# Hot tables padded to 128 partitions, a new order for the first and the last unit, and half of every eviction moved to VectorE

## The chip, the cores and the metric

One core of a Trainium2 chip runs the whole kernel. The metric is the device time of one launch in microseconds (us). Engines are named as in the profile: PE is TensorE's matmul, PEld its weight load, DVE is VectorE, ACT is ScalarE, POOL is GpSimd, SP is SyncE. A q behind a name (SPq) is the engine's queue, which issues transfers.

## The reference, cut to what matters

A recommendation tower for 2048 samples. For every sample 26 rows of 128 numbers are fetched from 26 tables, all 351 pairwise dot products of the 27 vectors (dense and 26 fetched) are taken, and a small network is run on them.

```python
e = stack([tbl_f[ids[:, f]] for f in range(26)], axis=1)       # 2048 x 26 x 128
combined = concatenate([dense[:, None, :], e], axis=1)         # 2048 x 27 x 128
inter = einsum('bfd,bgd->bfg', combined, combined)             # gram matrix of each sample
z = concatenate([dense, inter[:, iu0, iu1]], axis=1)           # upper triangle, 351 values
h = concatenate([z, dense], axis=1)                            # 607 values
h = maximum(h @ W_top1 + b_top1, 0)                            # 607 x 512
h = maximum(h @ W_top2 + b_top2, 0)                            # 512 x 256
y = h @ W_top3                                                 # 256 x 1
```

Ten of the tables ("hot") have 1000 rows, 16 ("cold") have between 1000 and 125000.

## The kernel before, in words

The samples are cut into 16 tiles of 128, and two tiles (even, odd) make a unit: there are 8 units, numbered 0 to 7. Every engine has one program, written out by hand, and the engines meet only at semaphores (`wait_ge`, `then_inc`). The order of the calls in each engine's program is the schedule.

In a unit u TensorE does the following.

- **Look-ups of the ten hot tables** (`look_up(u, h)`, L339). A table lies in SBUF on 125 partitions of 8 rows. `spread_indices` (L326) lays the indices of two tables over the partitions in PSUM (`s_ps`), VectorE makes from them a one-hot matrix (`one_hot`, L517), and 16 matmuls multiply it with the low and the high part of the table into `l_ps`. There are two one-hot buffers, so one-hot n waits until look-up n-2 is done. ScalarE copies a pair of results to `xT` (`copy_hot`, L669).
- **Turns of the cold features** (`turn(t, r)`, L351): GpSimd has gathered the rows of a tile into `emb` with one indirect DMA for each feature (L299), in five runs a tile; TensorE transposes a run into the one bank `t_ps`, ScalarE copies it to `xT` (`copy_cold`, L679). Each fill of `t_ps` waits until the fill before it is emptied.
- **Gram matrices** (`gram(t, c)`, L369): four chunks a tile, 16 matmuls each, into `g_ps[c % 2]`. A chunk has four quadrants of 32 partitions that are copied to `zg` (`copy_gram`, ACT L690, DVE L534). `dve_parts` says which quadrants VectorE takes: 2 and 3, but none of the chunks 0 and 1 of the odd tile, where ScalarE takes all four. `gram` of chunk n waits for the copies of chunk n-2.
- **z**: VectorE packs a tile (`pack`: transpose L541, copy L546), TensorE turns it (`turn_z`, L377), ScalarE and VectorE cut it in a high and a low part (`copy_z` L699, `cut_z` L554).
- **Layers**: `layer(u, i)` is chunk i of a unit's layers, i = 0 to 3 the first layer, 4 and 5 the second, 6 the last. Each product is three matmuls (L381 to L383) on high and low parts. The output lies in `h_ps`, so that a chunk waits until ScalarE has taken the one before (L716, L717, L721); VectorE makes the low part (`cut_h`, L566). They run one or two units late, between the look-ups: in unit u, chunk 4 of unit u-2 (`layer(u - 2, M1)`) stands between the look-up of table 1 and `turn(even, 1)`.

GpSimd's gathers run ahead, held back by `keep_pace`: in unit 0 by `looked_up`, later by `gram_done` and `looked_up`. SyncE loads the ten hot tables (L252), each 500 KB, then the weights once eight tables are looked up. In unit 0 each table is also cut: ScalarE writes the high part (`table_part`, L657), VectorE the low part (`cut_table`, L521), and look-up h waits for `table_cut` of table h. VectorE does one-hot 0, cut 0, one-hot 1, cut 1, and then one-hot h, cut h.

At the end (`last_first_layer`) TensorE finishes all layers of unit 6, then does the dense part of unit 7's first layer, turns the last z, and does unit 7's layers one after the other.

## Time and profile before

| what | value |
|---|---|
| median of 3 runs | 469.08 us (467.02 to 470.16) |
| time of the profiled execution | 467.5 us |
| its span (first to last instruction) | 465.7 us |
| mean granted TensorE clock, of full speed | 0.972 |
| PE busy | 404.9 us, 87% of the span |
| DVE busy | 299.2 us, 64% |
| POOL busy | 249.2 us, 54% |
| ACT busy | 189.1 us, 41% |

Busy times are averages over parts of the kernel with different limits: the loading of unit 0, seven units that look alike, and the end. The start of a unit is the start of its first look-up: 78.6 us for unit 1, 287.1 us for unit 6.

### The profile page before, as it was taken

To read this page: it belongs to the slowest core of one execution; us is meant where nothing else is said; L and a number is where in the kernel's file an instruction comes from. 1 tells how busy PE (TensorE), PEld (TensorE's weight loads), DVE (VectorE), ACT (ScalarE), POOL (GpSimd) and SP (SyncE) were. 2 spreads that over 40 slices of the span, in tenths; PEclk is the share of its full clock that TensorE was granted. 3 is DMA by queue.
4 is the path that set the end of the run, shared out by engine and by line. 5 is a ranking of instruction groups with operands and counts; after the bars stand their busy time and mean duration, and the time that the engine had idled before them with its cause. 6 is when DMAs were issued, how large, how long until landed. Compare 5 with 4: busy or idle time off the path is not lost.

```text
span 465.7 us, 8172 instructions
## 1 busy us (share of the span) xinstructions
PE 404.9 (87%) x3344; PEld 391.5 (84%) x3344; DVE 299.2 (64%) x290; ACT 189.1 (41%) x411; POOL 249.2 (54%) x263
## 2 busy tenths in 40 slices
PE   0677599799889999899899999899889999899975
PEld 0667488689889998789889998799889998799974
DVE  6677646987478755767478755776476755863431
ACT  1242254525523354324533354334523364234623
POOL 6555655665656555555656565555655565554000
PEclk9977889999999999999999999999998999999999
DMA  5444811111111111111111111111111111111000
GB/s 134 138 151 151 231 42 41 52 42 46 46 46 41 44 42 46 38 39 50 41 53 38 43 47 45 42 41 46 46 46 33 41 46 42 41 39 42 1 1 1
DMA packets 13616, 25.58 MB, mean 55 GB/s; under 512 B 4846, under 2 KB 7614, under 8 KB 13580
## 3 DMA queue, kind: packets, MB, share of 16 engines
q0 software_dynamic: 8192, 16.79, 14.1%
q1 hardware_dynamic: 5292, 8.27, 5.4%
q8 instruction: 27, 0.44, 0.4%
q14 instruction: 9, 0.07, 0.0%
q10 hardware_dynamic: 96, 0.00, 0.0%
HBM read 25.04 MB, written 0.01 MB: 54 GB/s over the span
## 4 chain that ended last, share of the span: by engine, by line
PE 71%; ACT 8%; another core or an unknown queue 6%; SPq 6%; DMA 5%; issue 3%; DVE 0%; ACTq 0%
PE l_ps L339 26%; PE g_ps L369 23%; DMA stage<-in_tbl 5%; SPq L252 5%; PE t_ps L351 5%; PE h_ps L381 4%; PE h_ps L382 4%; PE h_ps L383 4%; ACT zg L690 3%; ACT xT L679 2%; PE t_ps L377 1%; PE s_ps L326 1%; PE h_ps L424 1%; ACT h L721 1%
## 5 line engine op out<-in xcount | busy, mean ns | idle before, releaser
L299 POOL DMA_INDIRECT emb<-in_tbl,idx x256 | 248.4, 970 | 177.5 <-issue 61.2
L517 DVE TENSOR_TENSOR onehot<-s_ps,row_of 125x2048 fp32r<-125x2048 f32 x80 | 180.9, 2286 | 37.9 <-PE s_ps L326 30.2
L369 PE MATMUL g_ps<-xT 128*123 128x108 f32 x1024 | 120.0, 272 | 9.7 <-ACT zg L690 7.0
L369 PEld LDWEIGHTS g_ps<-xT 128*123 128x123 f32 x1024 | 115.1, 188 | 12.1 <-ACT zg L690 8.3
L339 PE MATMUL l_ps<-onehot,hot_low 125*128 125x256 f32 x640 | 98.2, 298 | 15.7 <-DVE hot_low L521 9.5
L339 PEld LDWEIGHTS l_ps<-onehot,hot_low 125*128 125x128 f32 x640 | 84.4, 196 | 19.3 <-DVE hot_low L521 8.8
L339 PE MATMUL l_ps<-onehot,hot_high 125*128 125x256 f32 x640 | 94.0, 292 | 0.0
L339 PEld LDWEIGHTS l_ps<-onehot,hot_high 125*128 125x128 f32 x640 | 86.6, 200 | 0.0
L690 ACT COPY zg<-g_ps 27x216 f32<-27x216 f32 x160 | 52.7, 329 | 56.4 <-PE g_ps L369 54.6
L669 ACT COPY xT<-l_ps 128x512 f32<-128x512 f32 x40 | 31.8, 795 | 91.9 <-PE l_ps L339 73.5
L534 DVE COPY zg<-g_ps 27x216 f32<-27x216 f32 x96 | 36.9, 384 | 49.6 <-PE g_ps L369 48.8
L679 ACT COPY xT<-t_ps 128x384 f32<-128x384 f32 (+1 forms) x80 | 48.2, 603 | 17.8 <-PE t_ps L351 16.9
L351 PE MATMUL t_ps<-ident,emb 128*128 128x128 f32 x272 | 44.1, 278 | 2.5 <-issue 1.4
L566 DVE TENSOR_TENSOR h_low<-h,h_high 128x256 fp32r<-128x256 f32 x32 | 13.6, 424 | 38.5 <-issue 22.2
L351 PEld LDWEIGHTS t_ps<-ident,emb 128*128 128x128 f32 x272 | 32.8, 146 | 3.3 <-ACT xT L679 1.7
L381 PE MATMUL h_ps<-z_high,wz_low 128*128 128x256 f32 (+1 forms) x112 | 33.9, 303 | 1.1 <-ACT y_sb L725 1.1
L541 DVE STREAM_TRANSPOSE zf<-zg 128x864 f32<-128x864 f32 x16 | 30.6, 1911 | 2.0 <-DVE zg L534 0.5
L382 PE MATMUL h_ps<-z_low,wz_high 128*128 128x256 f32 (+1 forms) x112 | 31.6, 282 | 0.0
L383 PE MATMUL h_ps<-z_high,wz_high 128*128 128x256 f32 (+1 forms) x112 | 31.5, 282 | 0.0
L326 PE MATMUL s_ps<-hot_idx,ident 80*128 80x256 f16 x80 | 16.5, 290 | 12.6 <-DVE onehot L517 8.5
L716 ACT ACTIVATE h_high<-h_ps,small_s 128x256 fp32r<-128x256 f32 x28 | 13.3, 475 | 25.5 <-PE h_ps L383 19.2
L657 ACT CAST hot_high<-stage 125x1024 fp32r<-125x1024 f32 x10 | 10.4, 1045 | 32.1 <-DMA stage<-in_tbl 32.1
(49 smaller groups left out, 298.5 us busy)
## 6 DMA issues: line engine op xcount, KB each, us to landing
stage<-in_tbl SPq DMA_DIRECT2D x10, 500.0 KB
emb<-in_tbl,idx POOLq DMA_INDIRECT x256
emb<-in_r_dense_features SPq DMA_DIRECT2D x16, 64.0 KB
wz<-in_W_pairs SPq DMA_DIRECT2D x1, 512.0 KB
w2s<-in_W_top SPq DMA_DIRECT2D x1, 512.0 KB
wz<-in_W_dense SPq DMA_DIRECT2D x1, 256.0 KB
wd<-in_W_dense SPq DMA_DIRECT2D x1, 256.0 KB
wz<-in_W_pairs SPq DMA_DIRECT2D x1, 216.0 KB
```

The costliest lines, as they stand in the source:

```text
L299: pool.indirect_dma_start(emb[:, t % 2, place, :], None, tables[f][:, :], bass.IndirectOffsetOnAxis(ap=idx[:, t, f:f + 1], axis=0)).then_i ...
L339: last = pe.matmul(l_ps[:, h % 2, :], part[:, h, P * k:P * (k + 1)], onehot[(NH * u + h) % ONEHOTS][:, k, :], start=(part is hot_low and k ...
L351: last = pe.transpose(bank[:, n, :], emb[:, t % 2, place, :], ident[:])
L369: last = pe.matmul(g_ps[c % 2][0:TALL, i, 0:WIDE], four.rearrange("d s f -> d (s f)")[:, 0:TALL], four[:, :, 0:FEATS], start=True, stop=True)
L381: pe.matmul(out, w_low, x_high, start=start, stop=False)
L382: pe.matmul(out, w_high, x_low, start=False, stop=False)
L383: return pe.matmul(out, w_high, x_high, start=False, stop=stop)
L517: dve.tensor_tensor(onehot[n % ONEHOTS][:], here, rows, ALU.is_equal).then_inc(onehot_ready, 1)
L534: last = dve.tensor_copy(*gram_out(t, j, c))
L669: act.copy(xT[:, :, :, place:place + 2], l_ps[:].rearrange("d h (a s) -> d a s h", a=2)).then_inc(hot_out, 1)
L679: act.copy(xT[:, t % 2, :, places[0]:places[-1] + 1], t_ps[:, 0:len(places), :].rearrange("d f s -> d s f")).then_inc(emptied, 1)
L690: last = act.copy(*gram_out(t, j, c))
```

## The change

1. **Tables on 128 partitions.** The host pads each hot table to 1024 rows and stacks the ten; `stage`, `hot_low`, `hot_high`, `onehot` and `row_of` have 128 partitions instead of 125. Eight rows lie on a partition as before.
2. **Unit 0.** VectorE does one-hots 0 and 1 first, then cuts 0, 1 and 2, and then cuts table h+1 behind one-hot h. ScalarE does the high parts of tables 0 to 3 first and each later one two or more places earlier. The zeroing of `xT`'s pads (two memsets, L580) goes from VectorE to GpSimd.
3. **Evictions.** VectorE takes quadrants 2 and 3 of every chunk. On VectorE `pack(even)` stands between `copy_gram(odd, 0)` and `copy_gram(odd, 1)`; before, it stood ahead of `copy_gram(odd, 2)`, with no copies of the odd tile's first two chunks on VectorE.
4. **turn(even, 1) ahead of layer(u-2, 4)**, on TensorE and, as `copy_cold(even, 1)`, on ScalarE.
5. **The end.** Chunk 5 and the last layer of unit 6 go between the parts of unit 7; the two layers of unit 7 are interleaved, with the second layer's sums in banks of their own (`l_ps`, `s_ps`).

```diff
-        with nc.sbuf_tensor("stage", [HOT_P, NH, HOT_ROWS * D], F32) as stage:
+        with nc.sbuf_tensor("stage", [P, NH, HOT_ROWS * D], F32) as stage:
         def dve_parts(t, c):
-            return () if t % 2 and c < 2 else (2, 3)
+            return (2, 3)
         def hidden_place(u, i):
-            if u == UNITS - 1 and i < M1:
+            if u < UNITS - 1:
+                return h_ps[:, 0:UNIT]
+            if i < M1:
                 return g_ps[i // 2][:, 4 * (i % 2):4 * (i % 2) + 2, :].rearrange("m a s -> m (a s)")
-            return h_ps[:, 0:UNIT]
+            return (l_ps, s_ps)[i - M1][:, 0, :]
...
+            for a in range(2):
+                last = pool.memset(xT[:, a, :, FEATS:ROWS], 0.0)
+            last.then_inc(pads_zero, 1)
...
+            def last_second_part(k):
+                pe.wait_ge(h_cut, M1 * (UNITS - 1) + k + 1)
+                for i in range(M2):
+                    last = second_chunk(UNITS - 1, i, k, k == 0, k == M1 - 1)
+                    if k == M1 - 1:
+                        last.then_inc(h_done, 1)
+            def last_layers():
+                layer(UNITS - 2, M1)
                 pe.wait_ge(out_act, CHUNKS * TILES)
                 pe.wait_ge(out_dve, dve_chunks(TILES - 1, CHUNKS - 1))
                 pe.wait_ge(dense_cut, UNITS)
                 for i in range(M1):
-                    hidden_chunk(u, i, PQ, True, False)
+                    hidden_chunk(UNITS - 1, i, PQ, True, False)
                 turn_z(TILES - 1)
+                layer(UNITS - 2, M1 + 1)
                 pe.wait_ge(z_cut, TILES)
+                last_first_part(0)
+                last_first_part(1)
+                last_second_part(0)
+                last_first_part(2)
+                last_second_part(1)
+                last_first_part(3)
+                last_second_part(2)
+                layer(UNITS - 2, M1 + M2)
+                last_second_part(3)
+                layer(UNITS - 1, M1 + M2)
...
                 look_up(u, 1)
+                turn(even, 1)
                 if u >= 2:
                     layer(u - 2, M1)
-                turn(even, 1)
...
             one_hot(0, 0)
+            one_hot(0, 1)
             dve.memset(zc[:, PAIR_ROWS:], 0.0)
-            for a in range(2):
-                last = dve.memset(xT[:, a, :, FEATS:ROWS], 0.0)
-            last.then_inc(pads_zero, 1)
-            cut_table(0)
-            one_hot(0, 1)
-            cut_table(1)
+            for h in range(3):
+                cut_table(h)
...
                 copy_gram(even, 3)
+                copy_gram(odd, 0)
                 pack(even)
+                copy_gram(odd, 1)
                 copy_gram(odd, 2)
...
+            for h in range(4):
+                table_part(h)
...
+                copy_cold(even, 1)
                 if u >= 2:
                     layer(u - 2, M1)
-                copy_cold(even, 1)
...
+            layer(UNITS - 2, M1)
+            copy_z(TILES - 1)
+            layer(UNITS - 2, M1 + 1)
+            for i in range(M1):
+                layer(UNITS - 1, i)
+            layer(UNITS - 2, M1 + M2)
             for i in range(M1, LAYERS):
-                layer(UNITS - 2, i)
-            copy_z(TILES - 1)
-            for i in range(LAYERS):
                 layer(UNITS - 1, i)
...
+    laid["hot_tables"] = _np.stack([
+        _np.pad(laid[f"tbl_{f}"], ((0, P * HOT_ROWS - laid[f"tbl_{f}"].shape[0]), (0, 0))) for f in HOT])
```

`last_first_part(i)` is the loop over the three z chunks of chunk i of the first layer, which stood in `last_first_layer`; `second_chunk` is the three matmuls of the second layer for one k.

## Rows read from the trace of the kernel before

**Rows 1.** Busy time by stretch: us, then each engine; PEclk, DMA share, GB/s last.
```profile
27.00:45.00 18.00, 13.73 (x76) 12.28 (x76) 13.34 (x9) 6.83 (x8) 9.38 (x10) 0.72 0.43 149
48.00:54.00 6.00, 2.54 (x18) 2.08 (x18) 3.50 (x3) 2.10 (x3) 4.37 (x5) 1.00 1.00 268
235.30:287.10 51.80, 48.98 (x420) 47.67 (x419) 34.86 (x33) 21.98 (x49) 30.59 (x32) 1.00 0.17 44
```

**Rows 2.** Who waited for whom: us in total, times, longest us.
```profile
PE t_ps L377 <- ACT xT L679: 11.6, 6, 2.1
PE g_ps L369 <- ACT zg L690: 7.0, 7, 1.0
```

**Rows 3.** The one-hots' group: count | busy us, mean ns | idle before, releasers.
```profile
L517 DVE TENSOR_TENSOR onehot<-s_ps,row_of 125x2048 fp32r<-125x2048 f32 x80 | 180.9, 2286 | 37.9 <-PE s_ps L326 30.2 <-PE l_ps L339 5.3 <-issue 1.5
```

**Rows 4.** Timeline of unit 0: start us, us, engine, line, [idle before <-releaser].
```profile
3.78 1.25 POOL L299 DMA_INDIRECT emb<-in_tbl,idx  x1 [2.30 <-DMA idx<-in_ids]
4.80 2.29 DVE L517 TENSOR_TENSOR onehot<-s_ps,row_of 125x2048 fp32r<-125x2048 f32 x1 [0.78 <-PE s_ps L326]
...
13.47 2.06 PE L339 MATMUL l_ps<-onehot,hot_low 125*128 125x256 f32 x8
...
15.32 1.66 PE L339 MATMUL l_ps<-onehot,hot_high 125*128 125x256 f32 x8
...
52.56 1.04 ACT L657 CAST hot_high<-stage 125x1024 fp32r<-125x1024 f32 x1 [3.50 <-DMA stage<-in_tbl]
...
53.64 1.23 DVE L521 TENSOR_TENSOR hot_low<-stage,hot_high 125x1024 fp32r<-125x1024 f32 x1 [2.50 <-ACT hot_high L657]
53.96 1.73 POOL L299 DMA_INDIRECT emb<-in_tbl,idx  x1 [0.30 <-issue]
...
54.92 2.08 PE L339 MATMUL l_ps<-onehot,hot_low 125*128 125x256 f32 x8 [3.33 <-DVE hot_low L521]
...
56.80 1.91 PE L339 MATMUL l_ps<-onehot,hot_high 125*128 125x256 f32 x8
```

**Rows 5.** Timeline of unit 5's gram chunks, from the even tile's third.
```profile
278.07 0.78 DVE L534 COPY zg<-g_ps 27x216 f32<-27x216 f32 x2 [0.19 <-PE g_ps L369]
...
278.48 3.66 PE L369 MATMUL g_ps<-xT 128*123 128x108 f32 x32 [0.44 <-ACT xT L679]
...
278.96 1.88 DVE L541 STREAM_TRANSPOSE zf<-zg 128x864 f32<-128x864 f32 x1
...
280.88 0.35 DVE L546 COPY zc<-zf 128x364 f32<-128x364 f32 x1
...
281.73 2.84 ACT L690 COPY zg<-g_ps 27x216 f32<-27x216 f32 x8 [2.83 <-PE g_ps L369]
283.14 1.97 PE L369 MATMUL g_ps<-xT 128*123 128x108 f32 x16 [1.00 <-ACT zg L690]
...
285.27 1.87 PE L369 MATMUL g_ps<-xT 128*123 128x108 f32 x16
```

**Rows 6.** Timeline of the start of unit 6.
```profile
296.53 0.47 ACT L721 ACTIVATE h<-h_ps,small_s 128x256 f32<-128x256 f32 x1 [4.33 <-remote]
...
296.90 0.47 ACT L679 COPY xT<-t_ps 128x384 f32<-128x384 f32 x1
297.43 0.55 PE L377 MATMUL t_ps<-ident,zc 128*128 128x128 f32 x3 [2.07 <-ACT xT L679]
```

**Rows 7.** Timeline of unit 7 and the end.
```profile
437.75 1.36 ACT L690 COPY zg<-g_ps 27x216 f32<-27x216 f32 x4 [1.10 <-PE g_ps L369]
...
441.30 1.87 PE L369 MATMUL g_ps<-xT 128*123 128x108 f32 x16
...
450.91 0.56 DVE L554 TENSOR_TENSOR z_low<-t_ps,z_high 128x384 fp32r<-128x384 f32 x1 [4.55 <-ACT z_high L699]
451.52 0.39 PE L381 MATMUL g_ps<-z_high,wz_low 128*128 128x256 f32 x1 [1.16 <-DVE z_low L554]
...
462.05 1.02 PE L424 MATMUL h_ps<-small_s,h 128*128 128x1 f32 x8 [0.66 <-ACT h L721]
```

More of the change, by code:

```diff
@@ L49, in pair_rows, with dlrm_tower @@
     return out
-def dlrm_tower(nc, dense, ids, hot_ids, tables, w_pairs, w_dense, w_dense2, w2, small, y):
+def dlrm_tower(nc, dense, ids, hot_ids, hot_tables, tables, w_pairs, w_dense, w_dense2, w2, small, y):
     B, D = dense.shape
@@ L390, in hidden_chunk, with second_chunk @@
                                 z_high[0:rows, q, :], z_low[0:rows, q, :], start, stop)
+            def second_chunk(u, i, k, start, stop):
+                cols = slice(P * i, P * (i + 1))
+                return in_parts(hidden_place(u, M1 + i), w2_high[:, k, cols], w2_low[:, k, cols], h1_high[:, k, :],
+                                h1_low[:, k, :], start, stop)
             def layer(u, i):
-                out = hidden_place(u, i)
                 n = (LAYERS - 1) * u + i
@@ L415, in layer @@
                     for k in range(M1):
-                        last = in_parts(out, w2_high[:, k, cols], w2_low[:, k, cols], h1_high[:, k, :],
-                                        h1_low[:, k, :], k == 0, k == M1 - 1)
+                        last = second_chunk(u, i - M1, k, k == 0, k == M1 - 1)
                     last.then_inc(h_done, 1)
@@ L499, in _ @@
                 gram(odd, 3)
-            for i in range(M1, LAYERS):
-                layer(UNITS - 2, i)
-            last_first_layer()
-            for i in range(M1, LAYERS):
-                layer(UNITS - 1, i)
+            last_layers()
         @block.vector
```

82 lines of the change are left out of this document (36 added, 46 removed).

## The prediction

> **What bounds the kernel now.** I read the busy times by stretch first. In a middle unit TensorE works 49.0 of 51.8 us at full clock and VectorE 34.9, so TensorE's own order of work sets the pace and only some 3 us a unit are idle [rows 1]. In unit 0 it is otherwise: between 27 and 45 us TensorE has work for 13.7 of 18 us, with many of its matmuls at half clock (granted clock 0.72), and the DMA engines are busy for a share of 0.43 while they move only 149 GB/s. The last look-up (table 9) starts at 54.92 after 3.33 us of idling until the table's cut, and that cut waited for ScalarE, which waited for the table [rows 4]. Then I read the waits: in six units TensorE idles before the turn of z (11.6 us in all), and in seven before a gram chunk (7.0 us) [rows 2]. The timelines say where: rows 5 for the gram chunks, rows 6 for the unit's start, rows 7 for the end.
>
> **Part 1, unit 0.** The tenth table of 500 KB is there at 52.56 [rows 4], so a table takes 5 us now. The weights, loaded later in 128-partition pieces, run the DMA engines at a share of 1.00 and 268 GB/s, gathers included [rows 1]. With gathers at some 45 GB/s (the middle units' 44 [rows 1]), 220 GB/s are left, so a table takes 2.4 us and the last one lands near 28 us. That is ahead of its use, so another chain sets the pace: VectorE's. By the Trainium skill, "DMA: Bandwidth & Descriptors", section "Why a DMA increments its semaphore by 16 and not by 1", a transfer uses the largest number of engines up to 16 that divides its outer dimension: 5 for 125 partitions, 16 for 128. The estimate by that rule would be three times the tables' pace; no row here shows a 125-partition load alone.
>
> VectorE's chain: the first one-hot starts at 4.80 [rows 4] and each takes 2.29 [rows 3]; two end at 9.4. The memsets of the pads are gone from VectorE; on GpSimd they fall into the 2.30 us in which it waits for the indices [rows 4] and cost nothing (if they were longer than that, each us would delay all gathers by one). The cut of table 0, 1.23 us [rows 4], ends at 10.7. Look-up 0 takes 3.5 us as now, cold (13.47 to 16.98 [rows 4]), and ends near 14.3. One-hot 2 starts there, and then a cut and a one-hot alternate: 3.5 us a table. One-hot 9 starts at 14.4 + 7 x 3.5 = 38.9 and ends at 41.2. Look-up 9 ends 1.9 us later at full clock (43.1) or 3.9 us later at half, as now (54.92 to 58.71 [rows 4]; 45.1). TensorE needs 2.4 us of full-clock work for each 3.5 us, 70% against 13.7 busy of 18 now, part of it slow; I take a half-clock stretch once more: 44.5 instead of 58.7, **14.2 us gained**. Bounds: 15.6 with full clock throughout; 2 if the tables come no faster.
>
> GpSimd is the cover that could fail. From 14.3 it has 25 gathers to issue for this unit, 0.95 + 0.30 us each [rows 4]: 31 us, to 45.6, then the landing. A gather beside a table cut takes longer, 1.73 instead of 0.95 (53.96, in the cut of 53.64 [rows 4]). The Trainium skill, "SBUF — State Buffer", section "SBUF: two separate sides", has a reason against this change: a VectorE instruction with two SBUF inputs and GpSimd lock each other out of a shared pair of ports. Ten cuts at 0.78 each would add 7.8 us at most, and the last gather would be issued by 53.4; TensorE wants it for the odd tile's last turn about 7 us into the gram chunks, near 51.5. So this cover holds at the mean stretch and costs 2 to 3 us at the worst; it is in rival B.
>
> **Part 2, evictions.** Now: TensorE issues the odd tile's chunks 0 and 1 from 278.48 to 282.1. Chunk 0 should be done at 280.4, but ScalarE, idle for 2.83 us, starts its copy at 281.73; its eight quadrants run 2.84 us, the first four done at 283.1, when chunk 2 starts, 1.00 us late. Chunk 3 starts at 285.27 [rows 5]. So completions of TensorE reach others over 1 us late here; in unit 7, which has no gathers left, the same copy started at once (437.75 [rows 7]). New: VectorE copies two quadrants in 0.78, from 281.7 to 282.5, and chunk 2 starts 0.65 earlier. But the pack, 1.88 + 0.35 us [rows 5], is queued next, now 3.5 us later than before, and behind it the copy of chunk 1 (0.78), on which chunk 3 waits: 282.5 + 2.3 + 0.8 = 285.6 against 285.27. The turn of z waits for the pack too (284.8, covered by the same wait). The ScalarE stall goes, a VectorE chain is late next: **0.4 us lost** in each unit, unit 7 included (same sum from 437.7): 3.2 us in all. Bounds: if the completions come in time, 0.8 gained a unit (6 gained); if they are held longer, rival E. The next unit's pack, and one-hot 2 behind it, only shift along.
>
> **Part 3, turn(even, 1) first.** In unit 6's start ScalarE idles 4.33 us for the layer chunk's completion, then does its activation (0.47), then the copy that empties `t_ps`, and TensorE idles 2.07 us before the turn of z [rows 6]. The turn and the copy no longer stand behind the layer. If the turn's completion comes before the hold begins, the whole wait goes: 11.6 us over six units [rows 2]. If it is released together with the layer's, only the activation's 0.4 us goes: 2.4 us. The layer moves behind it and its activation is ready as before; spreads and one-hots have idle time in front of them (30.2 us for `s_ps` over the kernel [rows 3]). Since a TensorE that runs ahead lets GpSimd run longer bursts, and completions are late in bursts, I take 1.5 us a unit: **9.0 gained**.
>
> **Part 4, the end.** Now chunk 3 of the last tile issues until 442.9, z's low part ends at 451.47, the last matmuls start at 462.05 [rows 7]: 8.6 and 10.6 us. New, first part: completion 0.3, copy 0.78, pack 2.3, turn 0.6, the two cuts of z 0.5 + 0.56: 5.2 us, beside which TensorE does unit 6's chunk 4 and the dense part; gain 3.4. Second part: 36 + 24 matmuls at 0.12 (36 of them from 451.52 to 456.1 [rows 7]) are 7.2, unit 6's last layer 0.8, one wait for the first low part 0.5, then completion and two activations 1.2: 9.8; gain 0.8. Together **4.2 gained**; bounds 2 (two more waits like the 1.16 us before 451.52 [rows 7]) and 5.
>
> **Sum.** 14.2 - 3.2 + 9.0 + 4.2 = 24.2 us. The profiled execution took 467.5 (span 465.7): 443.3. The median of the runs lies 1.6 above it: **445**. A measurement of this kernel can tell about 1% from no change.
>
> **The rivals.**
> A. The turn's completion is released with the layer's (for: both follow within 0.3 us; against: the look-up just before them is copied in time). Part 3 gives 2.4: 451.6. Chance 0.15.
> B. Unit 0 is held by gathers or by half clock: part 1 gives 9 to 10 instead of 14.2: 450. For: 0.72 of clock at a like load [rows 1]. Against: TensorE has less idling. Chance 0.12.
> C. Everything hidden works out: part 3 whole, evictions neutral: 445 - 2.6 - 3.2 = 439. Chance 0.13.
> D. The tables come no faster, so that the change doesn't do what it says: part 1 gives 2: 457. Against: the weights' 268 GB/s [rows 1]. Chance 0.03.
> E. Slower: the completion of the odd tile's chunk 0 is held as long as the 4.33 us of rows 6, not 1.3. VectorE's copy, the pack, the second copy and chunk 3 all stand behind it: 3 us more in each of eight units, 24, which eats the gain; with the one-hots then late by another 1 us each it is 477. It decides from 3 us on. Nothing in rows 5 shows such a hold there. Chance 0.03.
> The forecast's own case, 441 to 449, has 0.54.
>
> **Range and chances.** 437 to 454 holds the forecast, A, B and C and leaves out D, E and mixtures. Faster by over 1%: 0.95; within 1%: 0.02; slower: 0.03.
>
> **What would show it.** Part 1: look-up 9 ends near 44.5 instead of 58.7, tables never waited for after the second, DMA share near 1 until about 28 us. Part 2: the waits for ScalarE's copies before gram chunks gone, a wait of 1.4 us for VectorE's copy before the odd tile's chunk 3 in each unit. Part 3: no wait of the turn of z for `t_ps`; a middle unit near 50.9 us instead of 52.2. Part 4: 15 us from the end of the last gram chunk to the last layer instead of 19.1. I would be most wrong if late completions move with the new bursts of gathers.

## The result and the profile after

The changed kernel takes **456.5 us** (median of 10 runs) where the kernel before took 468.9 (10 runs): a ratio of 0.974, 95% interval 0.971 to 0.976. It is 12.4 us faster. One run of each took far longer (993 and 2194 us); neither moves its median. The prediction was 445, with a range of 437 to 454: the sign was right, the size was half of what was forecast, and the time lies outside the range. The profiled execution took 456.1 us, its span is 454.1, its mean granted clock 0.971.

First the busy times by stretch (columns as in [rows 1]; matmuls or instructions in brackets). The stretch from 5 to 23 us had a DMA share of 0.55 and 148 GB/s before.

```profile
5.00:23.00 18.00, 12.69 (x79) 11.38 (x79) 16.41 (x11) 9.23 (x11) 12.64 (x12) 1.00 0.90 324
27.00:45.00 18.00, 13.98 (x113) 12.88 (x112) 17.44 (x10) 4.61 (x7) 14.45 (x12) 1.00 0.48 149
46.00:58.00 12.00, 2.85 (x19) 2.28 (x18) 1.54 (x4) 2.50 (x6) 7.13 (x9) 0.64 0.15 40
58.00:72.00 14.00, 13.71 (x105) 13.50 (x103) 7.16 (x14) 5.42 (x14) 6.13 (x7) 0.82 0.13 37
232.40:283.90 51.50, 49.36 (x420) 47.84 (x420) 36.15 (x37) 20.51 (x45) 30.34 (x32) 1.00 0.17 44
```

Read the first busy time of each line, that of PE (13.98 us in the second line). From 27 to 45 us TensorE now does 113 matmuls where it did 76 [rows 1]: unit 0 runs as forecast. But from 46 to 58 us, right behind the last look-up, it works 2.85 of 12 us, and the granted clock is 0.64 there and still 0.82 in the next stretch, in which it works 13.71 of 14 us. The middle unit (fifth line) is busy for 49.4 of 51.5 us. Now the timeline of unit 0, which answers to [rows 4].

```profile
10.46 2.04 PE L342 MATMUL l_ps<-onehot,hot_low 128*128 128x256 f32 x8 [0.58 <-issue]
...
14.49 0.94 POOL L302 DMA_INDIRECT emb<-in_tbl,idx  x1 [2.04 <-PE l_ps L342]
...
20.11 1.78 POOL L302 DMA_INDIRECT emb<-in_tbl,idx  x1 [0.30 <-issue]
...
40.16 1.20 PE L342 MATMUL l_ps<-onehot,hot_low 128*128 128x256 f32 x8
...
42.35 0.60 ACT L690 COPY xT<-l_ps 128x512 f32<-128x512 f32 x1 [5.20 <-PE l_ps L342]
...
43.01 1.97 PE L372 MATMUL g_ps<-xT 128*123 128x108 f32 x16 [0.25 <-ACT xT L690]
44.81 0.49 PE L354 MATMUL t_ps<-ident,emb 128*128 128x128 f32 x3
...
47.47 0.67 ACT L711 COPY zg<-g_ps 27x216 f32<-27x216 f32 x2 [4.04 <-PE g_ps L372]
...
50.25 0.48 ACT L700 COPY xT<-t_ps 128x384 f32<-128x384 f32 x1 [2.11 <-remote]
50.78 1.11 PE L354 MATMUL t_ps<-ident,emb 128*128 128x128 f32 x4 [3.55 <-issue]
...
52.59 0.94 POOL L302 DMA_INDIRECT emb<-in_tbl,idx  x1 [0.30 <-issue]
56.04 0.67 ACT L711 COPY zg<-g_ps 27x216 f32<-27x216 f32 x2 [5.31 <-remote]
56.04 0.78 DVE L558 COPY zg<-g_ps 27x216 f32<-27x216 f32 x2 [7.78 <-remote]
56.28 0.94 POOL L302 DMA_INDIRECT emb<-in_tbl,idx  x1 [2.74 <-remote]
...
57.49 0.90 PE L354 MATMUL t_ps<-ident,emb 128*128 128x128 f32 x3 [5.60 <-ACT xT L700]
```

Look-up 9 starts at 40.16 instead of 54.92 and ends at 42.3. What follows is the point of this case. The even tile's gram chunk 0 (43.01 for 1.97 us) is over at 44.98, yet ScalarE, idle for 4.04 us, starts its copy at 47.47. The odd tile's turn of 44.81 is over at 45.30; its copy starts at 50.25. The turn of 50.78 is over at 51.9, and its copy, like the two gram copies, starts only after 56. Three engines start within 0.3 us of each other at 56, all released by "remote" (a semaphore whose sender the profile doesn't name): the messages had not got through. The message that a TensorE step is done is called its completion below; one that reaches its waiter late is held.

Beside it GpSimd issues gathers without a break from 14.49 to 53.5, 27 of them, each 0.94 us with 0.30 between. But the first part of this run holds nothing: up to 43 us every completion of TensorE whose record is in the trace arrives within 0.01 us, that of look-up 9 too (over at 42.32, copied at 42.35). From 18.87 to 38.87 every other gather stands beside a table cut and takes 1.78 us, so that one starts every 1.67 us on the mean. From 38.87 on none is lengthened, and twelve follow each other at 1.25 us. The completions beside the first four of them are still in time; that of 44.98, between the fifth and the sixth, is the first that is late. The stall ends at 56.0, 2.5 us after the last of the twelve has been issued. Unit 1 starts at 71.9 where it started at 78.4 (77.0 in a second trace of the kernel before): of the gain of 14.8 us at look-up 9, 6.5 are left.

The middle units, first the gram chunks of unit 5 (before: [rows 5]), then the start of unit 6 (before: [rows 6]).

```profile
274.96 3.66 PE L372 MATMUL g_ps<-xT 128*123 128x108 f32 x32 [0.50 <-ACT xT L700]
278.14 0.78 DVE L558 COPY zg<-g_ps 27x216 f32<-27x216 f32 x2 [2.86 <-PE g_ps L372]
...
278.95 1.89 DVE L565 STREAM_TRANSPOSE zf<-zg 128x864 f32<-128x864 f32 x1
279.07 1.94 PE L372 MATMUL g_ps<-xT 128*123 128x108 f32 x16 [0.45 <-issue]
...
281.26 1.59 DVE L558 COPY zg<-g_ps 27x216 f32<-27x216 f32 x4
...
282.19 1.94 PE L372 MATMUL g_ps<-xT 128*123 128x108 f32 x16 [0.29 <-DVE zg L558]
...
292.18 0.49 PE L380 MATMUL t_ps<-ident,zc 128*128 128x128 f32 x3
293.53 0.47 ACT L742 ACTIVATE h<-h_ps,small_s 128x256 f32<-128x256 f32 x1 [3.82 <-remote]
```

Chunk 2 starts 4.11 us behind chunk 0 instead of 4.66, and chunk 3 7.23 behind it instead of 6.79, since VectorE's copy stands behind the pack: 0.4 us lost, as forecast. The turn of z waits for nothing any more; the activation still waits 3.82 us for its completion, but nobody stands behind it.

One unit is different. Unit 3 takes 57.2 us where the others take 51; this is its stall.

```profile
188.30 0.95 POOL L302 DMA_INDIRECT emb<-in_tbl,idx  x1 [1.65 <-issue]
...
192.41 0.95 PE L431 MATMUL h_ps<-small_s,h 128*128 128x1 f32 x8
...
193.29 0.94 POOL L302 DMA_INDIRECT emb<-in_tbl,idx  x1 [0.30 <-issue]
...
196.91 0.16 ACT L746 COPY y_sb<-h_ps 128x2 f32<-128x2 f32 x1 [2.29 <-remote]
...
197.21 0.55 PE L384 MATMUL h_ps<-z_high,wz_low 128*128 128x256 f32 x1 [3.46 <-issue]
```

Five gathers in a row from 188.30 and two more at 194.76 and 196.01; the last layer's matmuls are over at 193.4, their copy starts at 196.91, and TensorE idles 3.46 us for it.

The end (before: [rows 7]): the odd tile's chunk 3, the first of the second layer's matmuls, the last matmuls.

```profile
433.95 1.94 PE L372 MATMUL g_ps<-xT 128*123 128x108 f32 x16 [0.29 <-DVE zg L558]
...
443.68 0.39 PE L384 MATMUL l_ps<-h_high,w_low 128*128 128x256 f32 x1 [0.31 <-DVE h_low L590]
...
450.51 1.02 PE L431 MATMUL h_ps<-small_s,h 128*128 128x1 f32 x8 [0.62 <-ACT h L742]
```

From chunk 3 to the end of the span it is 20.15 us instead of 24.4.

Where the 11.6 us of the two spans are, by the starts of the units (their first look-ups):

| part of the span | forecast | measured |
|---|---|---|
| start to unit 1 (part 1, and part 2 once) | -13.8 | -6.5 |
| unit 1 (part 2) | +0.4 | +0.5 |
| units 2, 4, 5, 6 (parts 2 and 3) | -4.4 | -4.5 |
| unit 3 (the same) | -1.1 | +3.9 |
| unit 7 and the end (parts 2, 3, 4) | -5.3 | -5.0 |

So nearly all of the miss is in two places, unit 0 (7.3 us) and unit 3 (5.0 us), and in both a completion of TensorE arrives late beside a run of gathers. Units 2, 4, 5 and 6 meet their forecast as a sum only: they became 0.6, 0.3, 1.4 and 2.2 us shorter, where 1.1 was forecast for each.

### The profile page after: what moved, and what is told of

It reads as the page before. It is cut to its first block, busy times and chain, and to the rows that moved or that the text cites. A ratio compares the mean times of both kernels' runs of the same rounds, so it can differ in the third digit from the quotient of the medians.

```text
span 454.1 us, 8171 instructions
## 1 busy us (share of the span) xinstructions
PE 406.7 (90%) x3344; PEld 391.9 (86%) x3344; DVE 308.1 (68%) x320; ACT 177.5 (39%) x379; POOL 250.4 (55%) x265
## 3 DMA queue, kind: packets, MB, share of 16 engines
q0 software_dynamic: 8192, 16.79, 13.8%
## 4 chain that ended last, share of the span: by engine, by line
PE 76%; DVE 13%; issue 5%; ACT 3%; another core or an unknown queue 2%; DMA 1%; SPq 0%; DVEq 0%; ACTq 0%
PE l_ps L342 32%; PE g_ps L372 19%; PE t_ps L354 6%; PE h_ps L384 5%; DVE onehot L541 4%; PE h_ps L385 4%; PE h_ps L386 4%; DVE zf L565 4%; DVE zg L558 2%; PE s_ps L329 2%; DVE hot_low L545 2%; PE h_ps L431 1%; ACT zg L711 1%; ACT xT L700 1%
## 5 line engine op out<-in xcount | busy, mean ns | idle before, releaser
L541 DVE TENSOR_TENSOR onehot<-s_ps,row_of 128x2048 fp32r<-128x2048 f32 x80 | 180.5, 2285 | 33.5 <-PE s_ps L329 30.1
L372 PEld LDWEIGHTS g_ps<-xT 128*123 128x123 f32 x1024 | 116.3, 190 | 11.2 <-issue 7.6
L342 PE MATMUL l_ps<-onehot,hot_low 128*128 128x256 f32 x640 | 97.9, 295 | 6.6 <-issue 4.3
L342 PEld LDWEIGHTS l_ps<-onehot,hot_low 128*128 128x128 f32 x640 | 84.4, 196 | 9.4 <-issue 7.3
L342 PE MATMUL l_ps<-onehot,hot_high 128*128 128x256 f32 x640 | 91.4, 286 | 0.0
L558 DVE COPY zg<-g_ps 27x216 f32<-27x216 f32 x128 | 49.2, 384 | 55.5 <-PE g_ps L372 41.6
L342 PEld LDWEIGHTS l_ps<-onehot,hot_high 128*128 128x128 f32 x640 | 84.2, 195 | 0.0
L711 ACT COPY zg<-g_ps 27x216 f32<-27x216 f32 x128 | 42.0, 328 | 80.4 <-PE g_ps L372 69.3
L700 ACT COPY xT<-t_ps 128x384 f32<-128x384 f32 (+1 forms) x80 | 48.4, 605 | 23.6 <-PE t_ps L354 18.5
L354 PE MATMUL t_ps<-ident,emb 128*128 128x128 f32 x272 | 45.3, 283 | 11.6 <-ACT xT L700 6.3
L384 PEld LDWEIGHTS h_ps<-z_high,wz_low 128*128 128x128 f32 (+1 forms) x112 | 21.8, 194 | 4.5 <-issue 4.5
```

The costliest lines, as they stand in the source:

```text
L342: last = pe.matmul(l_ps[:, h % 2, :], part[:, h, P * k:P * (k + 1)], onehot[(NH * u + h) % ONEHOTS][:, k, :], start=(part is hot_low and k ...
L354: last = pe.transpose(bank[:, n, :], emb[:, t % 2, place, :], ident[:])
L372: last = pe.matmul(g_ps[c % 2][0:TALL, i, 0:WIDE], four.rearrange("d s f -> d (s f)")[:, 0:TALL], four[:, :, 0:FEATS], start=True, stop=True)
L384: pe.matmul(out, w_low, x_high, start=start, stop=False)
L541: dve.tensor_tensor(onehot[n % ONEHOTS][:], here, rows, ALU.is_equal).then_inc(onehot_ready, 1)
L558: last = dve.tensor_copy(*gram_out(t, j, c))
```

## The experiments

Theory **H**, as it was put before the runs: while GpSimd issues more than three or four gathers back to back, completions of TensorE reach the other engines late, and come when the run ends; in unit 0 the change made a run of 27. Rival **W**: the weights' loads, or a half clock of its own, hold unit 0. Rival **G** (L in some expectations): the gathers come late themselves. Rival **C**: parts 2 and 3 cause the stall. Rival **B**: the DMA traffic does it, whoever issues it. (These letters are the experiments' own, not those of the prediction's rivals.) All kernels are edits of the changed one unless said otherwise.

A warning on the comparison. The runs came in five groups, each with the kernel before in it: it took 468 us in three of the groups and 459 in two. The changed kernel was run beside the 468 alone and took 456.2 both times. Beside the 459 its nearest relative, with only the weights loaded later, took 456.1: there the whole change would be worth some 3 us and not 12. The groups differ in the changed order too. Unit 3 takes 55.5 to 57.2 us beside the 468 in every version with part 3 and without added pauses, and 50.8 to 51.0 beside the 459 in four versions (weights later, no gathers in unit 0, pack first, pack first with six pauses). Their units 2, 4, 5 and 6 take 52.4 us on the mean in the first two of these four and 51.3 in the changed kernel beside the 468, with the same order of work in these units. So versions are compared within a group where one offers, and a difference of 1 us a unit between groups means nothing.

### Does the stall come each time?

The changed kernel and the kernel before again, without an edit.

> The changed kernel itself, beside the others on one chip, since its time differs between chips. Expected: ratio to the kernel before near 0.974 as in the first measurement, and in the trace the same stall of TensorE between 45 and 58 us of unit 0.

Measured: 456.2 us, ratio 0.972 (0.968 to 0.977), the same stall.

> The kernel before itself, for a second trace of it. If its median is 459 us here: its units are shorter than those of the first trace in the waits, not in the work (its traced span near 456), and most of it in the gathers' runs and the holds behind them. If it is 468: as the first trace.

> The changed kernel beside it. If the 459 us are a faster chip, it takes 446 to 448 (ratio 0.974 again). If they are a course of the kernel before alone, it takes 453 to 457, and the ratio is 0.99.

Measured: 467.6 and 456.2 us; ratio of the changed kernel 0.974 (0.966 to 0.982). This group didn't meet the 459 us, and what makes them stays open. Span of the kernel before 466.7, with the waits of its first trace.

### Pauses between the gathers of unit 0

```
+ if (t == 1 and place >= 7) or (t == 2 and place <= 8):
+     pool.memset(rest[:], 0.0).then_inc(rested, 1)   # rest: 128 x 384, 0.43 us
+     rests += 1
+     pool.wait_ge(rested, rests)
```

> The changed kernel (456.5 us) with a pause of some 0.4 us on GpSimd (a memset of 384 columns on a spare tile) behind each gather from the odd tile's 7th cold feature in unit 0 to the 8th of the next tile, 18 in all. Theory H (completions of TensorE are held back while GpSimd issues more than three or four gathers at a pitch of 1.25 us, and come when the run of gathers ends): with a pitch of 1.7 us the holds of 2.4, 4.9 and 4.2 us between 45 and 56 us go, TensorE no longer idles 3.6 and 5.6 us there, and although the gathers are later by 4 us the kernel is 5 to 8 us faster: 449 to 451 us. Rival L (the gathers are simply late, or any gather in flight holds TensorE up): 18 pauses make them later still, 458 to 462 us, and the idling grows.

The kernel before was at 459.3 in this group. Measured: 455.4 us, neither the 449 to 451 of H nor the 458 to 462 of its rival. Its timeline, in unit 0 and then in unit 1:

```profile
42.80 0.43 POOL L310 MEMSET rest<- 128x384 f32 x1
...
44.74 0.67 ACT L718 COPY zg<-g_ps 27x216 f32<-27x216 f32 x2 [1.64 <-issue]
...
51.15 0.87 PE L361 MATMUL t_ps<-ident,emb 128*128 128x128 f32 x3 [3.65 <-DMA emb<-in_tbl,idx]
...
82.77 2.29 DVE L548 TENSOR_TENSOR onehot<-s_ps,row_of 128x2048 fp32r<-128x2048 f32 x1 [3.02 <-remote]
...
83.83 2.08 PE L349 MATMUL l_ps<-onehot,hot_low 128*128 128x256 f32 x8 [3.36 <-ACT xT L697]
```

ScalarE's copy starts at 44.74, when the gram chunk ends, not 2.5 us later; unit 1 starts at 66.1 instead of 71.9. Now the turn waits for a gather's rows (3.65 us): with pauses GpSimd itself is late, as rival G has it. Behind the pauses it catches up with ten gathers in a row (68.5 to 80.7), and the hold is back in unit 1, which takes 55.8 us instead of 51.7. The late completions went where the gathers at 1.25 us went; with a pause behind each (1.65 us from one to the next) none is late by over 0.01 us from 38 to 67 us, as far as their records are in the trace.

### Weights loaded later

`sp.wait_ge(looked_up, NH - 2)` becomes `sp.wait_ge(gram_done, 3)`.

> The changed kernel with the weights loaded once three gram chunks are done instead of once eight tables are looked up, so that they no longer move beside the gathers from 36.7 to 43 us. Theory H: the stall of unit 0 comes from runs of gathers, not from the bytes: 455.5 to 457.5 us, the idling of 3.6 and 5.6 us stays. Rival W (the weights on all 16 DMA engines put the gathers and the completions back): the idling goes, 447 to 450 us.

Measured: 456.1 us, unit 1's start as in the changed kernel (71.9), idle stretches of 2.1 and 7.0 us in unit 0. Rival W falls as far as the weights go.

### The gathers of unit 0 let go earlier

```
- if m >= 7:
-     pool.wait_ge(looked_up, 2 * (m - 7) // 5 + 1)
+ if m >= 16:
+     pool.wait_ge(looked_up, (m - 16) // 2 + 1)
```

> The changed kernel with the gathers of unit 0 let go earlier: the 8th to 16th wait for nothing, the others for every second gather one look-up more. The same number of gathers, only earlier, beside VectorE's work on one-hots and tables. Theory H (TensorE's completions reach other engines late while GpSimd issues gathers back to back at 1.25 us, and in unit 0 of the changed kernel that burst lies over the first gram chunks): the burst ends by about 45 instead of 53.5 us, so the waits of 2 to 5 us after 45 us go, unit 0 gives back about 6 us and unit 1 loses nothing, unlike with pauses: 6 us faster than the changed kernel. Rival G (the stall is the gathers' own lateness: TensorE waits for rows of the odd tile that GpSimd has not yet fetched): also about 6 us faster, but the completions of TensorE before 45 us would be late in neither, and those after it would stay late. Rival W (something else, such as the weights' loads or a half clock of its own): no change.

Measured: 458.2 us, 2 us slower than the changed kernel; a gain of 6 was expected, and that was wrong. The timeline says why:

```profile
25.97 0.94 POOL L302 DMA_INDIRECT emb<-in_tbl,idx  x1 [0.30 <-issue]
29.36 0.60 ACT L690 COPY xT<-l_ps 128x512 f32<-128x512 f32 x1 [9.18 <-remote]
29.37 2.29 DVE L541 TENSOR_TENSOR onehot<-s_ps,row_of 128x2048 fp32r<-128x2048 f32 x1 [10.76 <-remote]
...
30.02 2.08 PE L342 MATMUL l_ps<-onehot,hot_low 128*128 128x256 f32 x8 [10.17 <-ACT xT L690]
```

The stall is now from 19.8 to 30 us, among the look-ups, and TensorE waits there for ScalarE's copy, which waits for TensorE's own message, and not for rows of a table. The hold moved with the run (18 gathers, to 26.92), as H has it, and ended 2.4 us behind it; that speaks against G as the main cause. The number expected under H was wrong all the same: it took for granted that the look-ups can bear a hold.

### No gathers at all, and none in unit 0

SyncE loads 128 fixed rows of each cold table instead, with the same gates (the looked-up rows are therefore other ones than the reference's); in the second kernel only for the tiles of unit 0.

```
- pool.indirect_dma_start(emb[:, t % 2, place, :], None, tables[f][:, :],
-                         bass.IndirectOffsetOnAxis(ap=idx[:, t, f:f + 1], axis=0))
+ sp.dma_start(emb[:, t % 2, place, :], tables[f][0:P, :])
```

> The changed kernel without any gather: SyncE loads 128 fixed rows of each cold table in its place, with the same waits, sizes and semaphores, so the output is not the reference's; GpSimd does nothing after the start. The traffic is the same in bytes. Theory H: no completion of TensorE is late by over 0.5 us anywhere, the waits of ScalarE for layer chunks and of TensorE for copies mostly go, and all units take about 49 to 50 us: 430 to 440 us on a chip where the changed kernel takes 450 to 456. Rival G (late data): the units stay as they are in the middle, since there the gathers are in time; only unit 0 gains, 6 us in all. Rival B (the late completions come from the DMA traffic itself, not from GpSimd's issuing): the late completions and the time stay.

Measured: **426.7 us**, 29.5 less than the changed kernel beside it. By the semaphore events of the traces, 120 to 141 of the 336 completions of TensorE are over 0.2 us late in the changed kernel and 12 to 29 over 3 us (some 20 events are missing, so that only bounds can be given); here all 336 are there and none is late. The kernel before has about as many (102 to 134, and 14 to 46): the change didn't make more of them, it moved them to where others wait. A middle unit takes 48.6 us:

```profile
226.00:274.60 48.60, 48.30 (x421) 47.64 (x420) 36.53 (x38) 20.65 (x46) 0.00 (x0) 1.00 0.17 47
```

The same bytes at the same DMA share (0.17) as in the middle unit with gathers: rival B falls. The gathers cost some 3 us in every middle unit (51.5 against 48.6). Unit 0 is no clean test here: its rows stand behind the tables in SyncE's queue, TensorE waits 6.28 us for them before 20.39, and unit 1 starts at 67.8.

> The changed kernel with the gathers of unit 0 alone replaced by SyncE's loads of 128 fixed rows of each cold table (so the output is not the reference's); all other units gather as in the changed kernel. The prediction's term for part 1 is 14.2 us, 6 to 7 were seen. Theory H (with gathers late themselves as a smaller part): unit 1 starts at 60 to 62 us instead of 71.9, and no completion is late before 45 us; that is more than the missing 7.4, since the evictions of unit 0 are not late either. The units behind start as now: 444 to 447 us on a chip where the changed kernel takes 456. Rival W (half clock and the weights' loads hold unit 0): unit 1 starts at 68 or later.

Measured: 447.4 us (beside a kernel before of 459.1); in the traced execution the span is 441.8. Unit 1 starts at **62.2 us** instead of 71.9:

```profile
45.41 0.67 ACT L723 COPY zg<-g_ps 27x216 f32<-27x216 f32 x2 [1.64 <-PE g_ps L384]
...
47.40 0.60 PE L366 MATMUL t_ps<-ident,emb 128*128 128x128 f32 x4
...
49.05 0.55 PE L366 MATMUL t_ps<-ident,emb 128*128 128x128 f32 x3 [1.05 <-ACT xT L712]
```

The forecast of part 1 and part 2 would have put unit 1's start at 78.4 - 13.8 = 64.6. Without gathers in unit 0 it is 2.4 us earlier still, mostly because look-up 9 ends at 42.65 here, where the sum had 44.5, with the granted clock at 1.00 from 46 to 58 us. So all that is missing of the 14.2 us is due to the gathers. The weights are loaded in this very stretch here (DMA share 0.60 from 46 to 58 us), which ends W.

How much of it is G? An estimate: the last gather of the unit was issued by 51.04 in the changed kernel, and in the version with pauses TensorE's last turn started 1.75 us after its last gather had been issued (54.55, 56.30). That gives 52.8, and without gathers the last turn starts at 51.14. So mere lateness is worth some 1.7 us of the 9.7 us between the two starts of unit 1, and the rest, some 8 us, is held completions and the clock behind them.

Unit 3 has no stall in this run (50.8 us), though it gathers as before.

### Which property of the gathers it is

GpSimd issues plain loads of fixed rows, with the same gates, instead of gathers (`pool.dma_start`; the looked-up rows are again not the reference's).

> The changed kernel with GpSimd issuing, instead of gathers, plain loads of 128 fixed rows, same gates and bytes (output not the reference's). Theory H1 (what holds the completions is GpSimd's issuing of a DMA, whatever its form): late completions as with the gathers, if one issue takes about as long as the 0.94 us of a gather. Theory H2 (it is the gather's own work, its descriptors made row by row from the table of indices): no late completion, 427 us as with SyncE's loads.

Measured: **420.8 us**, no late completion, units of 48.4 to 48.7 us. GpSimd's group in this kernel, and the same group in the changed one:

```profile
L302 POOL DMA_DIRECT2D emb<-in_tbl x256 | 136.9, 540 | 242.7 <-PE l_ps L341 131.8 <-PE g_ps L371 72.9 <-PE t_ps L353 29.2
```

```profile
L302 POOL DMA_INDIRECT emb<-in_tbl,idx x256 | 248.3, 970 | 168.5 <-issue 61.3
```

It is neither the queue (8192 packets and 16.79 MB in the same software queue in both) nor that GpSimd issues (seven plain loads in a row hold nothing), but something in the gather: 0.97 us each against 0.54, with 0.30 us between two that the plain load doesn't have. Whether it is the gather's work or only that its longer issue fills the time, these runs don't tell apart.

Then the same gathers in longer runs. The gates of units 1 to 7 open earlier, in groups; no data comes later and nothing is added.

```
- pool.wait_ge(gram_done, 2 * CHUNKS * (u - 1) + (1, 2, 3, 4, 6, 8)[k])
+ pool.wait_ge(gram_done, 2 * CHUNKS * (u - 1) + (1, 1, 1, 1, 1, 1)[k])
- pool.wait_ge(looked_up, NH * u + k - 5)
+ pool.wait_ge(looked_up, NH * u + 5 * ((k - 6) // 5) + 1)
```

> The changed kernel with the gates of the gathers of units 1 to 7 opened earlier in groups: the same 32 gathers a unit, only earlier and in two or three unbroken runs of 10 to 12 instead of runs of 2 to 7. No data comes later. Theory H (an unbroken run holds completions from its fourth gather or so until it ends): holds of 5 us and more like unit 0's in every unit, the units at 53 to 57 us instead of 51.6: 468 to 495 us. Rival T (every gather costs the others a fixed time, in whatever grouping): unchanged, 452 to 460 us.

Measured: **596.3 us**, 140 us more than the changed kernel takes elsewhere, and far more than either theory said. Part of it is the clock, 0.86 on the mean instead of 0.97. There are runs of 10 and 12 gathers in every later unit, the middle units take 69 to 74 us, and in unit 0 the run is of 37:

```profile
65.06 0.94 POOL L302 DMA_INDIRECT emb<-in_tbl,idx  x1 [0.30 <-issue]
...
69.77 0.78 DVE L558 COPY zg<-g_ps 27x216 f32<-27x216 f32 x2 [21.61 <-remote]
...
71.22 0.90 PE L354 MATMUL t_ps<-ident,emb 128*128 128x128 f32 x3 [21.28 <-ACT xT L700]
```

VectorE waits 21.6 us for a completion due at 47.21 and TensorE 21.3, and both go on 3.8 us after the run has ended (66.01). The number of gathers and their total (256, 248 us) are as before; only their grouping changed. Rival T (a fixed cost for each gather) falls.

### The parts one by one

The kernel before with part 1 alone:

> The kernel before with part 1 alone (tables on 128 partitions, unit 0's order of cuts, pads on GpSimd); turns, evictions, packs and the end as before. The prediction's term is 14.2 us. Theory H (the longer burst of gathers holds TensorE's completions back after 45 us): look-up 9 ends near 42 to 45, but unit 0 ends only 6 to 8 us earlier than before, with the same stall between 47 and 58 us. Rival C (the stall comes from parts 2 or 3, which let TensorE run ahead): the full 14 us.

Measured: 464.0 us, 4.1 less than the kernel before beside it, ratio 0.991 (0.987 to 0.995); in the traced execution, one of its fastest, the span is 458.9 and unit 1 starts at 71.1 us. The stall of unit 0 is there, in the same places:

```profile
47.45 0.67 ACT L686 COPY zg<-g_ps 27x216 f32<-27x216 f32 x2 [4.10 <-PE g_ps L370]
...
51.44 1.11 PE L352 MATMUL t_ps<-ident,emb 128*128 128x128 f32 x4 [4.30 <-issue]
...
57.48 0.90 PE L352 MATMUL t_ps<-ident,emb 128*128 128x128 f32 x3 [4.92 <-ACT xT L675]
```

Rival C falls: part 1 brings its own stall.

Part 2 undone (`dve_parts` as before, the even tile's pack ahead of the odd tile's copies):

> The changed kernel with the evictions as before: ScalarE alone empties the odd tile's first two chunks, VectorE packs the even tile first. By the prediction VectorE's share costs 0.4 us in each of 8 units, so this is 3.2 us faster than the changed kernel. Rival P (the completions held back are the same for both engines and the split helps when one of them is behind): this is 3 to 6 us slower. By the traces of the middle units, where chunk 2 starts 0.55 us earlier and chunk 3 waits 1 us for VectorE's copy, 3 us faster.

Measured: 452.2 us against 456.2 beside it: VectorE's share, with its pack behind the first copy, costs **4.0 us**; the forecast said 3.2. In the traces it is 3.9, of which 1.7 lie in unit 3, whose stall is shorter here (55.5 us instead of 57.2), and 0.6 in unit 0; units 2, 4, 5 and 6 give 0.35 each. Chunk 3 is 2.14 us behind chunk 2 here, 3.12 in the changed kernel:

```profile
276.92 1.97 PE L372 MATMUL g_ps<-xT 128*123 128x108 f32 x16 [1.01 <-ACT zg L709]
...
279.06 1.87 PE L372 MATMUL g_ps<-xT 128*123 128x108 f32 x16
```

Part 3 undone (`turn(even, 1)` and its copy behind the layer again):

> The changed kernel with the turn of the even tile's run 1 and its copy put back behind layer chunk 4 of unit u-2. If that move is worth the 1.5 us a unit which the look-ups' starts show, six units give 9 us: 465 us. Rival: most of it is given back later in the unit to longer runs of gathers, as the units' lengths show (51.5 against 52.2 us): then 459 to 460 us.

Measured: 453.7 us (kernel before at 459.3 in this group). Both expectations, 465 and 459 to 460, missed: it is 2.4 us faster than the version with the weights later (456.1) of the same group, so there part 3 gained nothing. With these three there is a table of two by two, but its lower left number is from the group of the 459 and the others are from groups of the 468. Mean length of units 2, 4, 5 and 6, and of unit 3, in us, from one trace each:

| | turn behind the layer | turn first (part 3) |
|---|---|---|
| ScalarE evicts (as before) | 52.5; unit 3: 53.4 | 51.0; unit 3: 55.5 |
| VectorE's share (part 2) | 51.4; unit 3: 53.2 | 51.3; unit 3: 57.2 |

The three numbers beside the 468 can be compared: part 3 without part 2 gains 1.5 us a unit, the forecast's size, and part 2 costs 0.35 us behind it, the forecast's 0.4. The lower left number can't be set against them. In its own group the changed order (weights later) takes 52.5 us a unit and 51.0 in unit 3, so there part 3 loses 1.1 us in each of the four and gains 2.2 in unit 3. What parts 2 and 3 are worth without each other in one group, no run here shows. The stall of unit 3 came with part 3 in the groups of the 468 (3.46 us idle in both kernels of the right column) and didn't come in four versions beside the 459.

### Versions that could be better

The pack of the even tile ahead of VectorE's first copy of the odd tile:

```
- copy_gram(odd, 0)
  pack(even)
+ copy_gram(odd, 0)
  copy_gram(odd, 1)
```

> The changed kernel with one line moved: VectorE packs the even tile ahead of both copies of the odd tile's chunks 0 and 1. By the sum of the prediction's part 2 the pack then runs in the time in which chunk 0's completion is held (278.96 to 281.2 in the trace of before, the completion at 281.7), the copy of chunk 0 isn't delayed, and the wait of about 1 us before the odd tile's chunk 3 goes in seven units, with 0.8 us lost in unit 7: 449.5 to 451 us. Rival: the completion of chunk 0 comes early enough now that the pack is in its way, and the wait moves from chunk 3 to chunk 2: 456 to 457 us.

> The changed kernel with the pack of the even tile ahead of VectorE's first copy of the odd tile, once more, to set it against the other versions on one chip. The version with ScalarE's evictions was at 0.9646 of the kernel before; this one keeps VectorE's share but takes it behind the pack. If the whole loss of part 2 is the pack's place, it gains the 0.4 us per unit as well and the split's 0.8: 3 to 9 us faster than the changed kernel, 0.955 to 0.965 of the kernel before.

Measured: 449.9 us (beside 459.3) and **450.7** us (beside 468.1, ratio 0.963, 0.956 to 0.969). The middle units take 50.5 us in the second trace, and chunk 3 starts 2.10 us behind chunk 2 (277.95 and 275.85) instead of 3.12. So the loss was the pack's place, not VectorE's share (449.9 beside 456.1 with the weights later, in one group). It is the best version that computes the reference, some 5.5 us below the changed kernel.

Pauses everywhere, on the version with ScalarE's evictions (452.2 us): `pool.memset` on 128 x 384 behind every second gather, or on 128 x 768 behind every fourth.

> The version with ScalarE's evictions (4 us faster than the changed kernel), and behind every second gather of all units a pause on GpSimd of some 0.4 us (a memset with a wait for its end): 1.25 + 1.25 + 0.43 for two gathers, 47 us for the 32 of a unit of 51. Theory H with runs of over three or four gathers as the cause: no run is over two, late completions go nearly everywhere and the units fall towards the 48.5 us without gathers, except where GpSimd is then late: 15 us faster than without pauses at best. Rival L (a pause of 0.4 us is too short to let a message through, since even the wait for a unit's gate ends a hold only 1 to 2 us after the last gather): the holds stay, GpSimd is later by 7 us a unit, and the kernel is slower by 5 to 20 us.

> As the one before, but a pause of twice the length (some 0.8 us) behind every fourth gather. Theory H with the first three to four gathers of a run as harmless: as good as the pauses in pairs. Rival L (what counts is the length of the pause): better than the pairs, since 0.8 us let a held message through and 0.4 do not.

Measured: 453.5 and 455.0 us. Neither theory's number: no run is over two or four gathers here, and the holds don't go (134 to 160 and 116 to 144 completions over 0.2 us late, 119 to 145 without pauses). The middle units (2, 4, 5, 6) take 52.3 and 52.4 us on the mean instead of 51.0; unit 1 starts 1 to 2 us earlier.

So H as it was put is wrong in one point: an unbroken run is not needed. What goes with the holds in all these runs is the mean distance from one gather to the next. At 1.65 us (a pause behind each) and 1.67 (beside the table cuts) completions came in time; at 1.45 (a pause behind every second) they were up to 3.6 us late in unit 0, at 1.25 up to 22.5 us. That the pace is the cause is argued from these runs; none was made to test it.

> A version that computes everything: the changed kernel with the even tile's pack ahead of VectorE's first copy of the odd tile (0.9625 of the kernel before), and a pause of 0.43 us on GpSimd behind six gathers of the odd tile of unit 0 (places 7 to 12), where the table cuts end and the run goes on at 1.25 us. Theory H: the holds between 42 and 50 us shrink, unit 1 starts 2 to 4 us earlier, and with only 2.6 us of pauses GpSimd catches up in unit 1 without a long run: 446 to 448 us. Rival G (the gathers' own lateness is the rest): the gain is eaten by them, 450 to 452.

Measured: 450.3 us (beside 459.1). That is the time of the version without pauses: nothing gained. Unit 1 starts at 72.7. Behind the pauses the gathers go on at 1.25 us, from 48.67 to 63.4, and the hold comes there: the gram chunk that is over at 58.98 is copied at 65.31. It is rival G's number, but not its mechanism alone.

## Why the prediction was wrong, point by point

**The bound.** Right for the middle units and for unit 0 before the change, where the tables set the pace.

**Part 1, the tables.** They came sooner than forecast, which changed nothing, as VectorE's chain sets the pace here. The DMA share is 1.0 and the rate 358 to 390 GB/s up to 20 us, and the share 0.30 behind it; the sum had 268 GB/s, gathers included, and 28 us. From 5 to 23 us the share rose from 0.55 to 0.90 and the rate from 148 to 324 GB/s. Look-up 9 ended at 42.3 us, 2.2 earlier than the 44.5 of the sum, since there was no half clock (1.00 from 27 to 45 us). By the rule in the Trainium skill, "DMA: Bandwidth & Descriptors", section "Why a DMA increments its semaphore by 16 and not by 1", 128 partitions are spread over 16 engines and 125 over 5; the trace agrees with its direction.

**Part 1, the cover by GpSimd: the step that failed.** The text counted the gathers' own time (issued by 45.6 us, at worst 53.4) and priced the risk at 2 to 3 us. They were issued between the two, by 51.0 for the unit and with two more to 53.5. Their lateness was priced about right (some 1.7 us by the estimate above). But the main cost was put at nothing: the last twelve, at 1.25 us each, kept TensorE's completions from everyone for up to 8.8 us (the gram chunk over at 47.23, copied at 56.04). 7.3 us were lost, and without gathers in unit 0 they are all back (62.2 against a forecast of 64.6). Rival B had the right place and named the gathers, but only as rows that come late; it left part 1 a gain of 9 to 10 us, where 6.9 were measured (6.5, and 0.4 for part 2). The stretch of the gathers beside the table cuts was as in [rows 4]: 1.78 us instead of 0.94 in six of them, 1.57 in a seventh. By the Trainium skill, "SBUF — State Buffer", section "SBUF: two separate sides", a VectorE instruction with two SBUF inputs, as the cut is, and a GpSimd one that reads SBUF take a shared pair of ports one at a time; the trace agrees.

**Part 2.** Right in mechanism, and in size for the ordinary units: 0.4 us a unit, by the wait of chunk 3 for VectorE's copy. The total of 4.0 us by the run without it, 3.2 forecast, is near in part by luck, as 1.7 of it lie in the stall of unit 3, which the forecast didn't have.

**Part 3.** The mechanism was right: the turn of z no longer waits. The size, 1.5 us a unit, is met in the groups of the 468, on the mean; for the two parts together the ordinary units came out 1.1 us shorter, as forecast, but by 0.3 to 2.2 one by one, so that the fit is partly luck, and beside the 459 part 3 gained nothing in all. The second step that failed is here: the sum took 1.5 us in each of six units, and unit 3 lost 3.9 instead, where a run of five gathers meets the last layer's completion (a miss of 5.0 us with part 2). Rival A (both released together) didn't happen.

**Part 4.** Right: 4.2 forecast, 4.25 measured, and in both halves (5.2 and 9.6 us, 5.2 and 9.8 forecast; the terms that the prediction names for them add up to 5.0 and 9.7).

**Rivals of the prediction.** C (439) and D (457) were not it, though the time is near D's: the tables came at once. E (slower) didn't happen: the completion of the odd tile's chunk 0 was held as before, by some 1.2 us.

**Range.** The last sentence of the forecast named the cause, "late completions move with the new bursts of gathers", but no price stood beside it. The rows had one: 4.33 us [rows 6], beside a run of six gathers in the trace. A long run of gathers over a stretch with a chain of six messages (gram, copy, turn, copy, gram, copy) should have been priced as several such holds, 450 to 458, with a chance of its own.

**What stays open:** why the kernel before takes 459 us in some groups, and why unit 3 has its full stall only in the others; which part of a gather keeps the completions back, and whether it is the pace of the gathers, as argued above, or something that goes with it; what the changed kernel itself takes beside the 459.

## What to carry to other kernels

When a change lets one part run ahead, look at which engine then works without a break, and at who sends messages meanwhile; here the look-ups ended earlier, the gathers went on at full pace over the messages that now mattered, and that ate half of unit 0's gain. Gates on the issue of gathers that look like mere pacing can be worth more than the work they order: in groups of ten instead of two to six they cost 140 us. And compare versions that ran beside each other: the same change looked worth 12 us beside one level of the kernel before and some 3 beside the other.

## What the runs showed of the hardware

- Completions of TensorE arrive up to 22.5 us late (a gram chunk over at 47.21 in the kernel with long runs is copied at 69.77) while GpSimd issues gathers at 1.25 us (0.94 us each, 0.30 between). With plain loads, from SyncE or from GpSimd, none of 336 is late by over 0.02 us; with gathers 120 to 141 are, by over 0.2 us.
- A run holds nothing at its start: in the changed kernel the completion at 42.76, beside the fourth gather at full pace, was in time, and that at 44.98, beside the fifth or sixth, came 2.4 us late. The engines that wait start together some time after the run has ended: 2.5 us in the changed kernel (56.04), 2.4 and 3.8 us in two experiments (29.37 and 69.77).
- At 1.65 to 1.67 us from one gather to the next (pauses of 0.43 us behind each, or table cuts beside every other) the messages came in time; with pauses behind every second one, 1.45 us on the mean, there were as many late ones as without.
- A plain load issued by GpSimd takes it 0.54 us, a gather 0.97 on the mean and 1.78 beside a table cut.
- TensorE's granted clock was 0.64 in the 12 us of the stall and 0.82 in the 14 us of full work behind it: by an estimate from that mean, some 2.5 us of those 14 were the price of the clock alone (14 x 0.18).
